# End of the gather stage in a graph-and-experts layer: perceptron six groups behind, W1 loads moved, last three tiles normalised by VectorE, flag load moved

### What is the reference?

```python
def _L0_gnn_ref(x, edge_src, edge_dst, edge_weight, eps, w1, b1, w2, b2):
    msgs = edge_weight[:, None] * x[edge_src]
    agg = jax.ops.segment_sum(msgs, edge_dst, num_segments=N)
    h = (1.0 + eps[0]) * x + agg
    h = jax.nn.relu(h @ w1 + b1)
    return h @ w2 + b2
...
def _L0_ffn_ref(x, gate_w, gate_b, W1, b1, W2, b2):      # 8 experts, top 2
    xf = x.reshape(-1, Dd)
    logits = xf @ gate_w + gate_b
    probs = jax.nn.softmax(logits, axis=-1)
    top2_vals, top2_idx = jax.lax.top_k(probs, 2)
    cw = jnp.zeros((N, Ee), dtype=xf.dtype).at[jnp.arange(N)[:, None], top2_idx].add(top2_vals)
    def step(acc, params):
        w1, bb1, w2, bb2, we = params
        h = jax.nn.gelu(xf @ w1 + bb1, approximate=False)
        y = h @ w2 + bb2
        return (acc + we[:, None] * y, None)
...
xn = _layernorm(x, axis=-1)
x = x + _L0_gnn_ref(xn, ...) + _L0_mix_ref(xn[None], ...)[0]
x = x + _L0_ffn_ref(_layernorm(x, axis=-1)[None], ...)[0]
```

### What does the change do?

- `READY` falls from 8 to 6: the perceptron of tile t follows group 4t + 6, so that of tile 22 is done by groups 94 to 96 instead of 96 and later. Tiles 23 and 24 still come after the last group. The array `order`, from which the flag is computed, is read with the same shift, and tile 5 waits for one more step of the attention's sums.
- SyncE issues the first two W1 loads ahead of the store of tile 21 instead of behind it; the third waits for all 98 groups instead of 96.
- Tiles 22 to 24 are normalised by VectorE in one step (`settle`) with mean and reciprocal; ScalarE only takes their roots and copies the turned tiles.
- VectorE loads the flag before the last three logits instead of after them.
- In the general path, which doesn't run here, the square root becomes an iteration on VectorE, so that ScalarE has no part in it, and the router on ScalarE begins without waiting for VectorE.

```diff
...
     r_stat = sb("r_stat", [P, 2])
     c_loc = sb("c_loc", [P, NCH]); c_w = sb("c_w", [P, NCH]); c_dst = sb("c_dst", [P, NCH]); c_src = sb("c_src", [P, NCH], I32)
     base = sb("base", [1, -(-GROUPS // 8) * 8], I32)
+    READY = 6
+    SHORT = 2 * CH - READY
     far = sb("far", [1, 4]); flag = sb("flag", [1, 1], I32); idx = sb("idx", [P, 1], I32)
-    order = sb("order", [1, -(-GROUPS // CH) * CH]); ahead = sb("ahead", [1, GROUPS]); sorted_ = sb("sorted", [P, 1]); shift2 = sb("shift2", [P, NT])
+    order = sb("order", [1, -(-(GROUPS + SHORT) // CH) * CH]); ahead = sb("ahead", [1, GROUPS]); sorted_ = sb("sorted", [P, 1]); shift2 = sb("shift2", [P, NT])
     onehot = spare[:, 0:HOTS * CH * WIN].rearrange("p (b j n) -> p b j n", b=HOTS, j=CH)
 
     stats = sb("stats", [P, NT, 6]); mv = sb("mv", [P, NT, 2])
...
     ks_bd = halves(tail[:, 3 * (D + 1) + KH * D:3 * (D + 1) + (KH + 1) * D])
     mT, den, mzT = halves(eb2[:, 6 * D:7 * D]), eb2[:, 7 * D:8 * D], halves(eb2[:, 0:D])
 
-    READY = 2 * CH
     def mlp_bank(t):
         return bank[7] if t < 5 else bank[1] if t == NT - 1 else bank[6]
 
...
         pool.iota(iota_w[:, :], pattern=[[1, WIDE]], base=0, channel_multiplier=0,
                   allow_small_or_imprecise_dtypes=True).then_inc(S["consts"], 1)
 
-        pool.iota(order[:, :].rearrange("p (a b) -> p a b", b=CH), pattern=[[P, -(-GROUPS // CH)], [0, CH]], base=-P, channel_multiplier=0,
+        pool.iota(order[:, :].rearrange("p (a b) -> p a b", b=CH), pattern=[[P, -(-(GROUPS + SHORT) // CH)], [0, CH]], base=-P, channel_multiplier=0,
                   allow_small_or_imprecise_dtypes=True).then_inc(S["consts"], 1)
         pool.wait_ge(S["consts"], 3)
         pool.affine_select(out=ident[:, :], in_=ident[:, :], compare_op=ALU.not_equal, fill=1.0, base=0,
...
         dve.tensor_copy(base[:, 0:GROUPS], bank[6][0:1, 0:GROUPS])
 
         dve.wait_ge(S["consts"], 3)
-        dve.tensor_tensor(ahead[:, :], order[:, 0:GROUPS], bank[6][0:1, 0:GROUPS], ALU.subtract)
+        dve.tensor_tensor(ahead[:, :], order[:, SHORT:SHORT + GROUPS], bank[6][0:1, 0:GROUPS], ALU.subtract)
         dve_link(dve, dve.tensor_reduce(far[:, 0:1], bank[6][0:1, P:P + GROUPS], AX.X, ALU.max))
         dve.tensor_reduce(far[:, 1:2], ahead[:, :], AX.X, ALU.max)
         dve_link(dve, dve.tensor_scalar(far[:, 2:3], far[:, 0:1], float(WIN), None, ALU.is_ge))
...
                 ins = pe.matmul(win(g)[:, m * WIN:(m + 1) * WIN], ring[s][:, m * P:(m + 1) * P], onehot[:, g % HOTS, j, :],
                                 start=(j == 0 and m == 0), stop=(j == CH - 1), skip_group_check=True)
         ins.then_inc(S["win_ready"], 1)
-        if g >= READY and g % CH == 0:
-            pe_g1(pe, g // CH - 2)
-        if g > READY and g % CH == 1:
-            pe_g2(pe, g // CH - 2)
+        if g >= READY and (g - READY) % CH == 0:
+            pe_g1(pe, (g - READY) // CH)
+        if g > READY and (g - READY) % CH == 1:
+            pe_g2(pe, (g - READY) // CH)
 
     def pe_g1(pe, t):
         if t == 0:
...
         pe.wait_ge(S["win_added"], min(t * CH + READY, GROUPS))
         if 0 < t < NT - 1:
             pe.wait_ge(S["g2_done"], t)
+        if t == 5:
+            pe.wait_ge(S["kv_steps"], 3)
         for m in range(KH):
             for k in range(KH):
                 ins = pe.matmul(mlp_bank(t)[:, m * P:(m + 1) * P], g_w1[:, k, m * P:(m + 1) * P], aggT[:, k, t * P:(t + 1) * P], start=(k == 0), stop=(k == KH - 1))
...
                 for k, v in enumerate(load_values(mybir.EngineType.DVE, base[0:1, g:g + n], N, "a group's first node is a dst")):
                     first_of[g + k] = v
             dve.wait_ge(S["win_ready"], g + 1)
-            if g >= READY and g % CH == 0:
-                dve.wait_ge(S["g1_ready"], g // CH - 1)
+            if g >= READY and (g - READY) % CH == 0:
+                dve.wait_ge(S["g1_ready"], (g - READY) // CH + 1)
             if g > 0:
                 dve.wait_ge(S["win_added"], g)
             v = aggT[:, :, ds(first_of[g], WIN)]
             dve.tensor_tensor(v, v, win(g)[:, 0:KH * WIN].rearrange("p (h n) -> p h n", h=KH), ALU.add).then_inc(S["win_added"], 1)
             if g + HOTS < GROUPS:
                 build(g + HOTS)
-            if g > READY and g % CH == 2:
-                add_g2(g // CH - 2)
+            if g > READY and (g - READY) % CH == 2:
+                add_g2((g - READY) // CH)
 
         row = lambda t: xres[:, t, :]
         terms = [0] * NT
...
                 dve.wait_ge(S[done], count)
                 dve_link(dve, dve.bn_stats(stats[:, t, :], row(t)))
                 dve.bn_aggr(mv[:, t, :], stats[:, t, :]).then_inc(S["var_ready"], 1)
+
+        def settle(t):
+            dve.wait_ge(S["std_ready"], TAIL[0] + t + 1)
+            dve_link(dve, dve.reciprocal(inv2[:, t, 0:1], std2[:, t, 0:1]))
+            dve.wait_ge(S["n2_T"], t - 2)
+            dve.wait_ge(n2_stored[t % 3], 16 * (t // 3))
+            dve.tensor_scalar(xn2(t), row(t), mv[:, t, 0:1], inv2[:, t, 0:1], ALU.subtract, ALU.mult).then_inc(S["n2_ready"], 1)
 
         def invert(t):
             dve.wait_ge(S["std_ready"], 2 * t + 2)
...
                 dve_link(dve, dve.reciprocal(den, den))
                 dve.scalar_tensor_tensor(out=mT, in0=qT[:, :, i * P:(i + 1) * P], scalar=float(N), in1=halves(den),
                                          op0=ALU.mult, op1=ALU.mult).then_inc(S["mT_ready"], 1)
-        for t in range(NT - 3, NT):
+        for t in range(NT - 2, NT):
             add_g2(t)
-            if t - 1 in TAIL:
-                invert(t - 1)
-        invert(NT - 1)
+            settle(t - 1)
+        settle(NT - 1)
+        taken, = load_values(mybir.EngineType.DVE, flag[0:1, 0:1], 1, "the outcome of a comparison")
         for t in TAIL:
             keep_logits(t)
         dve.wait_ge(S["logit_kept"], NT)
+        return taken
 
     def act_graph(act):
         def relu(t):
...
         def relu_after(g):
             if g == READY:
                 act.wait_ge(S["rest_loaded"], REST)
-            if g >= READY and g % CH == 0:
-                relu(g // CH - 2)
+            if g >= READY and (g - READY) % CH == 0:
+                relu((g - READY) // CH)
 
         def roots(t):
             act.wait_ge(S["var_ready"], t + 1)
             act.activation(std2[:, t, 0:1], mv[:, t, 1:2], ACT.Sqrt, bias=epsln[:, 0:1]).then_inc(S["std_ready"], 1)
+            if t in TAIL:
+                return
             act.wait_ge(S["std_ready"], 2 * t + 1)
             act.activation(std2[:, t, 1:2], std2[:, t, 0:1], ACT.Copy, scale=-1.0).then_inc(S["std_ready"], 1)
 
...
         for t in TAIL:
             if t not in full[STEPS2 - 1]:
                 roots(t)
-            normalise(t)
-            if t - 1 in TAIL:
-                keep_turned(t - 1)
+            if t > TAIL[1]:
+                keep_turned(t - 2)
+        keep_turned(NT - 2)
         keep_turned(NT - 1)
 
 
 
 
-    for n in ("far_left", "far_free", "far_idx", "far_got", "far_scaled", "far_onehot", "far_sums", "far_added", "again_vector", "again_tensor", "again_stored", "stats_final", "std_final"):
+    for n in ("far_left", "far_free", "far_idx", "far_got", "far_scaled", "far_onehot", "far_sums", "far_added", "again_vector", "again_tensor", "again_stored"):
         S[n] = sem(n)
     WIDES = NP // WIDE
     assert NP % WIDE == 0
     far_row, far_hot = spare[:, 0:D], spare[:, D:D + WIDE]
     again_T = halves(z2)
-    AGAIN = 4 * NT + 1
+    AGAIN, ROOT_STEPS = 4 * NT + 1, 64
+    AGAIN_B = AGAIN + 4 + 3 * ROOT_STEPS
+    half_var = shift2
     again_x, again_xT = spare[:, 0:D], spare[:, D:2 * D]
 
     def pool_far(pool):
...
             for b in range(3):
                 pool.wait_ge(n2_stored[b], 16 * len(range(b, NT, 3)))
             with pool.Fori(0, NT) as t:
-                pool.wait_ge(S["again_vector"], t * 3 + (AGAIN + 2))
+                pool.wait_ge(S["again_vector"], t * 3 + (AGAIN_B + 1))
                 pool.sem_inc(S["pool_past"], 1)
                 pool.dma_start(xn2_rows[ds(t * P, P), :], again_x).then_inc(S["again_stored"], 16)
             pool.wait_ge(S["again_stored"], 16 * NT)
 
-    def dve_far(dve):
-        taken, = load_values(mybir.EngineType.DVE, flag[0:1, 0:1], 1, "the outcome of a comparison")
+    def dve_far(dve, taken):
         with dve.If(taken == 1):
             dve.scalar_tensor_tensor(out=c_w[:, :], in0=c_loc[:, :], scalar=float(WIN), in1=c_w[:, :], op0=ALU.is_ge, op1=ALU.mult).then_inc(S["far_left"], 1)
             dve.wait_ge(S["far_left"], 1)
...
             after(AGAIN)
             for t in range(NT):
                 ins = dve.bn_aggr(mv[:, t, :], stats[:, t, :])
-            ins.then_inc(S["stats_final"], 1)
-            dve.wait_ge(S["std_final"], 1)
+            ins.then_inc(S["again_vector"], 1)
+            after(AGAIN + 1)
+            dve.tensor_scalar(half_var[:, :], mv[:, :, 1], 0.5, LN_EPS / 2, ALU.mult, ALU.add).then_inc(S["again_vector"], 1)
```

(30 more changed lines are left out.)

### What does the profiler show before the change?

The page is one execution under the profiler, slowest core; times in us unless marked ns, Lnnn a source line. Parts: engine busy times, 40 slices in busy tenths (PEclk is TensorE's granted clock), DMA queues, the critical chain, the costliest instruction groups (busy, mean ns, idle before and its releaser), DMA issues.

```text
span 860.8 us, 14780 instructions
## 1 busy us (share of the span) xinstructions
PE 735.3 (85%) x5098; PEld 679.2 (79%) x5098; DVE 543.9 (63%) x1404; ACT 254.3 (30%) x695; POOL 506.2 (59%) x533
## 2 busy tenths in 40 slices
PE   2779999989999999999999999616799999999700
PEld 2569999878999999999999999515588888888600
DVE  5746666535756756756656554289677777777455
ACT  2811111102233333333332323442244444443200
POOL 1177777777777777777777777400555555555200
PEclk9989999978999999999999999755799999999955
DMA  8584444433333444454333355530122222222185
GB/s 244 162 239 132 133 127 134 107 106 107 110 109 116 116 114 118 113 166 116 113 113 110 113 156 168 214 104 0 49 75 77 72 81 75 75 74 77 42 253 193
DMA packets 62987, 103.29 MB, mean 120 GB/s; under 512 B 15177, under 2 KB 43806, under 8 KB 62787
## 3 DMA queue, kind: packets, MB, share of 16 engines
q0 software_dynamic: 24192, 66.09, 26.5%
q1 hardware_dynamic: 35153, 32.45, 12.2%
q10 hardware_dynamic: 3570, 3.80, 1.3%
HBM read 85.21 MB, written 17.09 MB: 119 GB/s over the span
## 4 chain that ended last, share of the span: by engine, by line
PE 73%; DVE 8%; DMA 7%; POOL 5%; issue 4%; ACT 2%; ACTq 0%; DVEq 0%; SPq 0%; POOLq 0%
PE bank L428 18%; PE bank L1245 15%; PE bank L539 10%; PE bank L528 5%; POOL e_w L415 5%; PE bank L1302 3%; PE bank L1309 3%; PE bank L445 3%; PE bank L561 2%; PE bank L451 2%; DMA e_w<-xn_rows,c_src 2%; PE bank L572 2%; PE bank L473 2%; DMA aggT<-expert_results 2%; PE bank L476 1%
## 5 line engine op out<-in xcount | busy, mean ns | idle before, releaser
L415 POOL DMA_INDIRECT e_w<-xn_rows,c_src x392 | 378.9, 967 | 153.9 <-issue 115.8
L428 PEld LDWEIGHTS bank<-spare,e_w 128*128 128x128 f32 x1568 | 192.2, 196 | 18.3 <-issue 13.8
L428 PE MATMUL bank<-spare,e_w 128*128 128x64 f32 x1568 | 191.8, 277 | 12.0 <-DMA e_w<-xn_rows,c_src 10.3
L1266 POOL DMA_INDIRECT aggT<-xn_rows,from_row x56 | 58.8, 1050 | 118.8 <-PE bank L1323 56.9
L611 DVE TENSOR_TENSOR aggT<-aggT,bank 128x128 f32 x98 | 27.7, 283 | 113.3 <-PE bank L428 75.2
L1245 PE MATMUL bank<-xT_parts,aggT_parts 128*128 x224 | 84.6, 388 | 2.3 <-DVE aggT_parts L1361 2.2
L1342 ACT ACTIVATE aggT<-bank,e_b 128x128 f32<-128x128 f32 x224 | 61.0, 384 | 85.2 <-PE bank L1309 85.2
L1272 POOL DMA_INDIRECT expert_results<-aggT,to_row x56 | 55.4, 990 | 34.4 <-DVE aggT L1372 25.9
L1245 PE MATMUL bank<-mix_w_parts,aggT_parts 128*128 x224 | 74.1, 342 | 0.0
L1359 DVE CAST aggT_parts<-aggT 128x256 fp32r<-128x256 f32 (+1 forms) x112 | 39.7, 354 | 38.1 <-ACT aggT L1342 32.2
L539 PE MATMUL bank<-xT,mix_w 128*128 128x128 f32 x400 | 61.6, 277 | 0.0
(11 more groups left out here) (222 smaller groups left out, 1386.9 us busy)
## 6 DMA issues: line engine op xcount, KB each, us to landing
e_w<-xn_rows,c_src POOLq DMA_INDIRECT x392, 2.8
aggT<-expert_results SPq DMA_DIRECT2D x12, 512.0 KB, 5.9
q_w<-in_L_ffn_W SPq DMA_DIRECT2D x4, 1024.0 KB, 6.5
e_w<-in_L_ffn_W SPq DMA_DIRECT2D x4, 1024.0 KB, 8.2
xn_rows<-e_w SPq DMA_DIRECT2D x5, 640.0 KB, 3.3
q_w<-xn_rows SPq DMA_DIRECT2D x25, 128.0 KB, 2.2
xn_rows<-q_w SPq DMA_DIRECT2D x25, 128.0 KB, 2.3
out<-aggT ACTq DMA_DIRECT2D x6, 512.0 KB, 4.2
```

The costliest lines, as they stand in the source:

```text
L415: pool.indirect_dma_start(out=ring[c % RING], out_offset=None, in_=xn_rows[:, :], in_offset=bass.IndirectOffsetOnAxis(ap=c_src[:, c:c + 1] ...
L428: ins = pe.matmul(win(g)[:, m * WIN:(m + 1) * WIN], ring[s][:, m * P:(m + 1) * P], onehot[:, g % HOTS, j, :], start=(j == 0 and m == 0), s ...
L1266: pool.indirect_dma_start(out=xg[:, b, :], out_offset=None, in_=xn2_rows[:, :], in_offset=bass.IndirectOffsetOnAxis(ap=from_row[:, 2 * i + ...
```

### What were the times without the change?

| | |
|---|---|
| median of 3 runs | 861.81 us (861.24 to 863.39) |
| the profiled execution | 862.75 us, span 860.8 us |
| PE (TensorE) busy | 735.3 us (85%) |
| DVE (VectorE) busy | 543.9 us (63%) |
| ACT (ScalarE) busy | 254.3 us (30%) |
| POOL (GpSimd) busy | 506.2 us (59%), of it the gathers of L415 x392 378.9 us, idle before them 153.9 us |
| chain that ended last | PE 73%, DVE 8%, DMA 7%, POOL 5%, issue 4%, ACT 2% |

### What happened to the run time?

Change in run time: -0.92%.

The changed kernel takes 854.12 us (median of 5 runs, 851.86 to 856.23), the kernel before 861.81 us (here also of 5); the ratio is 0.9908 with a 95% interval of 0.989 to 0.9927. It is 7.7 us faster. The profiled execution took 851.86 us, span 850.0 us, the lowest of its five, while the profiled one of before lay 0.9 us above its median. So the two spans differ by 10.8 us, and not all of that belongs to the change.

What follows compares the result with a forecast made beforehand. The prediction took a serial tail at the end of the gather stage to bound the kernel. Savings of 4.0 + 2.3 + 0.7 = 7.0 us, passed on whole to router and experts, gave 854.6 us, range 851.0 to 858.4.

Steps and rivals of the forecast that it cites:

- Term 1: Last window add to tiles 23 and 24's perceptron: without tile 22's perceptron and the W1 wait, TensorE starts about 4.0 us earlier.
- The side remark: End of the gather stage: W1 no longer collides with the last gathers' landing, a possible little more beyond the 7.0 us.
- Term 2: Last add_g2 to last turn: VectorE scaling and an earlier tile 22 cut 4.86 us to 2.6, 2.3 us less.
- Term 3: Last logits to router: without the flag load 1.35 us falls to 0.65, 0.7 us less.
- The way to the slower side: Gather stage: earlier W1 loads and shorter lead cost 0.1 us per group, giving about 864.6 us; chance of slower 0.02.

### Why the prediction came out right, and which of its steps did not

The forecast was 854.6 us (851.0 to 858.4) and the time 854.12 us. Its sum of 7.0 us had three terms; the traces show 8.3 us from the issue of the last gather to the router's first instruction (26.05 to 17.73 us) and the times 7.7 us.

**Main cause.** The new order of the W1 loads: the first two go out early, and the third waits for the last group. Given to the kernel before as its only edit it brought, in the trace of its fastest run, 7.0 of the 7.9 us from the last gather's issue to the last logits (24.70 to 17.73 us, 16.81 with the whole change); by the time ratio of 0.9951 (0.9925 to 0.9976) it is 4.2 us, about half of the gain. Taken out of the changed kernel it cost 5.0 us of the same stretch (16.81 to 21.78) and moved the time ratio from 0.9908 to 0.9947 (0.9933 to 0.9962), some 3.4 us. The 7.0 us were 1.5 from an earlier landing of the last gather, 1.8 from ScalarE, which no longer waits for a W1 piece ahead of tile 22's relu, and 3.6 from TensorE's clock, which stayed at 1.00. The rest of the gain is VectorE's normalisation, which took 3.1 us off its own stretch (7.06 to 3.95 us) in the traces; the times alone don't show it. The parts don't add up, as each hides some of the other.

**Term 1, 4.0 us between last window add and first product of tiles 23 and 24: right in size, wrong in what it credits.** The wait went from 4.28 to 0.34 us, 3.94 less. The prediction gave this to tile 22's earlier perceptron and to W1 together. With the W1 order alone, and the perceptron still eight groups behind, the wait was 1.45 us: 2.8 us of it are W1's. The other 1.1 are tile 22's, and they were given back one step earlier: group 97, the last group of edges, took 3.35 us in the changed kernel and 1.97 in that one, so that counted from the last gather's issue the first product started at 6.75 us, and at 6.52 with the perceptron eight groups behind. In these two traces the shorter lead bought nothing. It empties the place between groups 96 and 97 that tile 22's product had filled while the last gather was in flight. TensorE's wait there was 1.98 us, against 1.09 us with that product in place, and the granted clock, 1.00 until then, was 0.55 over group 97, where it had stayed at 1.00. In the kernel before, with the loads late, the product did not save the clock either: the wait was 1.36 us and the clock over group 97 0.64. That the forecast met the time although this step gained nothing is luck: an earlier landing and a higher clock at the end, which its sum left out, made up for it.

**The side remark that W1 no longer collides with the last gathers: right, and left out of the sum.** From the last gather's issue to the start of its group TensorE needed 4.48 us before and 2.93 after. The group itself ran slower (3.35 against 2.90 us), so 1.1 us stayed. Part of this may be scatter, as the same distance was 2.93 to 3.96 us over five kernels whose first two loads all went out at least 7.3 us ahead. When only the W1 order was put back into the changed kernel, three loads went out between 1.4 us ahead of the last gather and 0.2 us behind it, where in the kernel before all but the first were behind it; the DMA engines were at 0.92 of their time, and the distance was 6.97 us. So the cost of the collision depends on when the loads go out, and the trace of before showed a mild case. No run separates the two halves of the new order, the first two loads early and the third held back. The Trainium skill, "DMA: Bandwidth & Descriptors", section "Issuing engines are not separate DMA queues", says that transfers started by different engines run on the same DMA engines and interleave. The trace agrees: a gather of GpSimd's landed 4 us later when SyncE's loads were in flight (6.97 against 2.93 us).

**Term 2, 2.3 us from the normalisation: right in mechanism and size.** From the last add_g2 to the last turn 4.86 us became 2.41, 2.45 less. Beyond it the last turn and logits, which the prediction left at 2.2 us, took 1.54 with the clock back at 1.00. Set against both, tile 22's normalisation now stands between the two add_g2 on VectorE, and the stretch from first product to last add_g2 grew from 5.84 to 6.11 us. With ScalarE's normalisation put back and all else left, last add_g2 to last logits took 7.06 us instead of 3.95, and first product to last add_g2 5.56 instead of 6.11.

**Term 3, 0.7 us for the flag: mis-sized, 0.43.** From last logits to router 1.35 us became 0.92, and not 0.65. It reached 0.55 us in the kernel with ScalarE's normalisation, where VectorE had more time ahead of its logits. No run put the flag load back alone.

**The sum.** 1.11 (landing and group 97) + 3.94 - 0.27 + 2.45 + 0.66 + 0.43 = 8.32 us, against 4.0 + 2.3 + 0.7 = 7.0. What the sum left out (1.11 and 0.66) is more than what came out smaller, so the traces show 1.3 us more than forecast. That the median is 0.5 us from the forecast owes something to chance: the five runs spread over 4.4 us.

**The way to the slower side did not happen.** Between 250 and 350 us the granted clock was 1.00 and GpSimd busy 75.93 against 75.94 us, and from the first gather's issue to the last 496.8 us passed against 497.1. Throughout the stage the gathers are issued one after the other, and neither the earlier W1 loads nor the shorter lead touched their pace.

**What stays open.** Whether a lead of six or of eight groups is better with W1 early. With eight the stage took 16.33 us in the trace of the fastest run, against 16.81, but its six runs spread from 850.02 to 859.51 us and its ratio of 0.9929 (0.99 to 0.9957) overlaps with 0.9908. Why both kernels with a lead of eight and early W1 spread so much isn't known.

### What carries over to other kernels?

A large load that is issued when the last small gathers of a stage are in flight is paid for in their latency, on the critical path, even if nobody needs its data yet; issue it some groups earlier, where the consumer still has slack, and look for what stands in front of it in its queue's program order. Where an engine waits for the last transfer, look before you clear out the work that fills that wait: here moving it earlier cost the clock and gained nothing in the traces. And measure such a tail from an event that the change can't move, here the last gather's issue, since the start of the gathers alone lay 2 us apart in two traces (39.1 and 37.1 us).

### What did the runs show of the hardware?

- A wait of 1.98 us on TensorE, for the last gather, was followed by a granted clock of 0.55 over the next 3.48 us; with the wait filled by matmuls of constants it was 1.00, and sixteen matmuls took 1.90 instead of 3.35 us. In its one trace the work that computes nothing made the stretch from the last gather's issue to the last logits 1.1 us shorter (16.81 to 15.71 us); the intervals of the two time ratios overlap.
- Three 1 MB loads issued between 1.4 us ahead of a 128-row gather and 0.2 us behind it put off its arrival: 6.97 us from its issue to its use, against 2.93 to 3.96 us in five traces where two such loads had gone out at least 7.3 us earlier and the third had not yet.
- VectorE's 128x256 subtract-and-scale of SBUF data took 1.30 us when it started under a GpSimd subtraction that ran until 545.68 us, and 0.41 or 0.42 us elsewhere. The Trainium skill, "SBUF — State Buffer", section "SBUF: two separate sides", says that GpSimd and a VectorE instruction in a mode that uses two ports compete for one port pair, which whichever starts first holds for its whole instruction. The trace agrees in this one instruction: it ended 0.15 us behind GpSimd's. VectorE's statistics and add under the same subtraction took their usual 0.43 and 0.48 us. In the kernel with a lead of eight the same subtract-and-scale began 0.12 us ahead of the end of GpSimd's subtraction and took 0.41 us, so one instruction is all the evidence.
